# Graph network on one core: table stores reordered, four Q buffers, and a gather for the pad tile of each sweep

## The diff under test

- The first stage: Q gets four buffers instead of two, with `left_more` moved into `edge_keys`; SyncE stores the first chunks before the third part of `x` and before the span, relative and reset tables, which go between chunks 0 to 3. The clearing of the counts moves from GpSimd to ScalarE, that of `edge_keys` to the stage of normalization, the copies of the turned tables stand ahead of the copy of Q, and TensorE's products of chunk 0 ahead of the transposes of chunk 1.
- The stage of normalization: the factor table is stored ahead of all chunks, and VectorE's reciprocal of the factors comes after the second part of five and not the fourth.
- The sweeps: tile 831 is gathered, with 127 rows in the EdgeConv sweep and 126, 124 and 64 in the convolutions, and TensorE waits for it.

```diff
-        q_stored = [sem(f"q_stored{k}") for k in range(2)]
+        q_stored = [sem(f"q_stored{k}") for k in range(4)]
...
-        q_rows = rows[:, 0:2 * GROUP, :].rearrange("p (k t) d -> p k t d", k=2)
-        left_more = rows[:, 2 * GROUP:4 * GROUP, :].rearrange("p (k t) d -> p k t d", k=2)
+        q_rows = rows[:, :, :].rearrange("p (k t) d -> p k t d", k=4)
+        left_more = edge_keys[:, 0:CHUNK, :].rearrange("p a b -> p (a b)").rearrange("p (k t d) -> p k t d", k=2, t=GROUP)
...
-                    load_x(sp, 2)
-                    load_x(sp, 3)
-                    sp.wait_ge(tail_ready, 1)
...
-                    sp.dma_start(reset_tab.rearrange("(a q) e -> q a e", q=P), reset_bf).then_inc(stored[0], 16)
+                load_x(sp, 2)
                 for c in range(CHUNKS):
...
                     sp.dma_start(q_tab[c * CHUNK:c * CHUNK + n * P, :].rearrange("(t p) d -> p t d", p=P),
-                                 q_rows[:, k, 0:n, :]).then_inc(q_stored[k], 16)
-                    if c == 1:
+                                 q_rows[:, c % 4, 0:n, :]).then_inc(q_stored[c % 4], 16)
+                    if c == 0:
+                        load_x(sp, 3)
+                        sp.wait_ge(tail_ready, 1)
+                        sp.dma_start(x_all[0:N - TILES_X * P, TILES_X, :], x[TILES_X * P:N, :]).then_inc(x_landed[len(PIECES)], 16)
+                    if c == 4:
                         sp.dma_start(w2m[:, :], w2).then_inc(landed, 16)
...
                     sp.wait_ge(p2_made, c + 1)
                     ...                                    # the store of P
+                    if c == 0:
+                        ...                                # waits for span_stored, then loads lo_next and lo_pair
+                    if c == 1:
+                        ...                                # waits for table_turned, then loads lo_row
+                    if c == 2:
+                        ...                                # waits for rel_bf_ready, then stores rel_tab
+                    if c == 3:
+                        ...                                # waits for reset_ready, then stores reset_tab
...
                 def third_part(c):
+                    pool.memset(acc[:, c * CHUNK:c * CHUNK + n * P], -BIG)
                     pool.wait_ge(p1_made, c + 1)
...
-                    pool.memset(acc[:, c * CHUNK:c * CHUNK + n * P], -BIG)
-                    pool.memset(cnt[:, c * CHUNK:c * CHUNK + n * P], 0.0)
...
+                    if 2 <= s <= 4:
+                        table_copy((src_c, last_c, type_c)[s - 2], s - 1)
                     if 0 <= s - 1 < CHUNKS:
                         c = s - 1
...
-                        if c >= 2:
-                            act.wait_ge(q_stored[k], 16 * (c // 2))
+                        if c >= 4:
+                            act.wait_ge(q_stored[c % 4], 16 * (c // 4))
...
                     if s == 0:
+                        nc.scalar.activation(cnt, ident[0:R, None, :].to_broadcast([R, NP // P, P]), ACT.Copy, scale=0.0)
+                    if s == 1:
                         act.wait_ge(runs_ready, 1)
                         nc.scalar.activation(reset_bf, starts, ACT.Copy, scale=-BIG).then_inc(reset_ready, 1)
...
                         n = edges_of(i * SLOTS * GROUP + t) if isinstance(i, int) else P
+                        n = n or pads
                         if n:
...
         def rows_here(pe, s, k, t):
-            if isinstance(s, int) and not edges_of(s * GROUP + t):
-                return
...
-                    gather_rows(pool, q_tab, z_done)
+                    gather_rows(pool, q_tab, z_done, 127)
...
             def _(sp):
+                sp.wait_ge(spread_ready, 1)
+                with nc.allow_non_contiguous_dma("rows of 48 bytes"):
+                    sp.dma_start(fac_tab.rearrange("(t p) m -> p t m", p=P),
+                                 factor_parts.rearrange("p t c r -> p t (c r)")).then_inc(stored2[0], 16)
                 for c in range(CHUNKS):
...
-                    if c == CHUNKS // 2:
-                        sp.wait_ge(spread_ready, 1)
...
-                    if s == PARTS - 2:
+                    if s == 1:
                         dve.wait_ge(select_ready, 1)
                         nc.vector.reciprocal(factor, factor).then_inc(recip_ready, 1)
...
-                    gather_rows(pool, table, z_done)
+                    gather_rows(pool, table, z_done, (126, 124, 64)[layer])
```

More of the change, by code:

```diff
@@ L330, in _ @@
                     sp.dma_start(span_tab[0:COLS].rearrange("(a q) -> q a", q=P), lo_c).then_inc(span_stored, 16)
-                    load_x(sp, 2)
-                    load_x(sp, 3)
-                    sp.wait_ge(tail_ready, 1)
[L334 to L342, removed]
-                    sp.dma_start(reset_tab.rearrange("(a q) e -> q a e", q=P), reset_bf).then_inc(stored[0], 16)
+                load_x(sp, 2)
                 for c in range(CHUNKS):
-                    k, n = c % 2, width(c) // P
+                    n = width(c) // P
                     sp.wait_ge(q_taken, c + 1)
                     sp.dma_start(q_tab[c * CHUNK:c * CHUNK + n * P, :].rearrange("(t p) d -> p t d", p=P),
-                                 q_rows[:, k, 0:n, :]).then_inc(q_stored[k], 16)
-                    if c == 1:
+                                 q_rows[:, c % 4, 0:n, :]).then_inc(q_stored[c % 4], 16)
[4 more added lines that the diff above has]
+                    if c == 4:
                         sp.dma_start(w2m[:, :], w2).then_inc(landed, 16)
@@ L356, in _ @@
                                  p_parts[:, c % 4, 0:n, :, :]).then_inc(p_stored[c % 4], 16)
+                    if c == 0:
+                        with nc.allow_non_contiguous_dma("one value per tile"):
+                            sp.wait_ge(span_stored, 32)
+                            sp.dma_start(lo_next, span_tab[1:COLS + 1].rearrange("(a q) -> q a", q=P)).then_inc(span_landed, 16)
+                            sp.dma_start(lo_pair, span_tab[2 * GROUP:COLS + 2 * GROUP].rearrange("(a q) -> q a", q=P)
+                                         ).then_inc(span_landed, 16)
+                    if c == 1:
+                        sp.wait_ge(table_turned, 1)
+                        sp.dma_start(lo_row, span_tab[0:COLS].rearrange("(a n) -> a n", a=1)).then_inc(lo_row_landed, 16)
+                    if c == 2:
+                        with nc.allow_non_contiguous_dma("rows of 256 bytes"):
+                            sp.wait_ge(rel_bf_ready, 1)
+                            sp.dma_start(rel_tab.rearrange("(a q) e -> q a e", q=P), rel_bf).then_inc(stored[0], 16)
+                    if c == 3:
+                        with nc.allow_non_contiguous_dma("rows of 256 bytes"):
+                            sp.wait_ge(reset_ready, 1)
+                            sp.dma_start(reset_tab.rearrange("(a q) e -> q a e", q=P), reset_bf).then_inc(stored[0], 16)
                 sp.wait_ge(stored[0], 32)
                 sp.wait_ge(landed, 16 * (5 + LAYERS))
-                for k in range(2):
-                    sp.wait_ge(q_stored[k], 16 * ((CHUNKS + 1 - k) // 2))
                 for k in range(4):
+                    sp.wait_ge(q_stored[k], 16 * ((CHUNKS + 3 - k) // 4))
                     sp.wait_ge(p_stored[k], 16 * ((CHUNKS + 3 - k) // 4))
@@ L384, in _ @@
                 pool.memset(miss_bias[:, :], -1.0 / P)
-                pool.memset(edge_keys[:, :, 1], 0.0)
                 pool.drain().then_inc(consts_ready, 1)
@@ L561, in _ @@
                         act.wait_ge(pq_done, c + 1)
-                        if c >= 2:
-                            act.wait_ge(q_stored[k], 16 * (c // 2))
-                        nc.scalar.copy(q_rows[:, k, 0:n, :], banks[2 + k][:, 0:n * P].rearrange("p (t d) -> p t d", d=P)
+                        if c >= 4:
+                            act.wait_ge(q_stored[c % 4], 16 * (c // 4))
+                        nc.scalar.copy(q_rows[:, c % 4, 0:n, :], banks[2 + k][:, 0:n * P].rearrange("p (t d) -> p t d", d=P)
                                        ).then_inc(q_taken, 1)
@@ L595, in _, with turn_x, products @@
                 pe.wait_ge(consts_ready, 1)
+                def turn_x(s):
+                    n = width(s) // P
+                    pe.wait_ge(x_landed[piece_of(s)], 16)
+                    if s >= 2:
+                        pe.wait_ge(xt_copied, s - 1)
+                    for t in range(n):
+                        last = nc.tensor.transpose(banks[s % 2][:, t * P:(t + 1) * P], x_all[:, s * GROUP + t, :], ident[:, :])
+                    last.then_inc(x_turned, 1)
+                def products(c):
+                    k, n = c % 2, width(c) // P
+                    pe.wait_ge(xt_copied, c + 1)
+                    if c == 0:
+                        pe.wait_ge(w1_ready, 1)
+                    if c >= 2:
+                        pe.wait_ge(left_ready, c - 1)
+                        pe.wait_ge(q_taken, c - 1)
```

(19 more changed lines are left out.)

## The computation

```python
def _L0_gnn_ref(x, edge_index, W1, b1, W2, b2, gamma, beta):
    x_i, x_j = x[dst], x[src]
    feat = jnp.concatenate([x_i, x_j - x_i], axis=-1)
    m = mish(feat @ W1 + b1) @ W2 + b2
    agg = jax.ops.segment_max(m, dst, num_segments=N_NODES)
    ...                                     # mean and var over the nodes
    return (agg - mean) * jax.lax.rsqrt(var + BN_EPS) * gamma + beta

def rgcn_conv(x, src, dst, etype, W, root, bias):
    xw = jnp.einsum('nd,rdo->rno', x, W)
    seg = etype * n + dst
    counts = jax.ops.segment_sum(jnp.ones(src.shape, dtype=x.dtype), seg, num_segments=r * n)
    msg = xw[etype, src] * (1.0 / jnp.maximum(counts[seg], 1.0))[:, None]
    return jax.ops.segment_sum(msg, dst, num_segments=n) + x @ root + bias

x = _layernorm(x + _L0_gnn_ref(x, ...), axis=-1)
res = x @ res_w + res_b
h = res + relu(rgcn_conv(x, ..., W1, root1, b1))      # and twice more, from h
x = _layernorm(x + h, axis=-1)
```

## Baseline

| what | before |
|---|---|
| median of three runs | 4426.51 us (4423.05 to 4427.75) |
| profiled execution, its own time / its span | 4413.52 / 4411.9 us |
| TensorE, busy | 3246.3 us (74%) |
| GpSimd, busy | 3213.3 us (73%) |
| VectorE, busy | 2693.7 us (61%) |
| ScalarE, busy | 1487.8 us (34%) |
| gathers of Q rows, L757 | 831, 959 ns each |
| gathers of h rows, L757 | 2493, 948 ns each |
| 62 to 86 us (24 us): VectorE / GpSimd / TensorE busy | 19.55 / 16.04 / 11.78 us |
| 14 to 32 us: share of the DMA engines busy | 0.78 |
| factor store, issue to landing | 13.1 us |

### One profiled run, no edit

One profiled execution on the slowest core, in us unless ns is written; L12 is line 12 of the kernel. 1 busy time (PEld: TensorE's weight loads), 2 busy tenths in 40 slices (PEclk: granted clock), 3 DMA queues, 4 the chain that ended last, 5 costly groups with the idle time before them and its releaser, 6 DMA issues. The chain is left out here.

```text
span 4411.9 us, 94959 instructions
## 1 busy us (share of the span) xinstructions
PE 3246.3 (74%) x18290; PEld 2675.6 (61%) x18290; DVE 2693.7 (61%) x10870; ACT 1487.8 (34%) x4297; POOL 3213.3 (73%) x3411
## 2 busy tenths in 40 slices
PE   4888888888657777777767767777776777677676
PEld 3566656565456666666656656666665666566665
DVE  4788888888756666666644444444444555555555
ACT  3667666667522222222221111111111222222221
POOL 5777777777367777777767777777776777777775
PEclk7877888888778778878877787777777777877777
DMA  5433333333232222222222222222222222222222
GB/s 143 110 97 98 95 98 98 98 97 98 52 72 70 69 70 69 70 69 69 70 57 65 65 65 65 65 65 66 65 65 58 72 72 72 72 72 72 72 72 59
DMA packets 367433, 336.61 MB, mean 76 GB/s; under 512 B 165833, under 2 KB 299925, under 8 KB 367382
## 3 DMA queue, kind: packets, MB, share of 16 engines
q0 software_dynamic: 106368, 217.81, 19.2%
q1 hardware_dynamic: 259636, 117.56, 10.3%
q10 hardware_dynamic: 1378, 0.69, 0.1%
HBM read 303.21 MB, written 32.45 MB: 76 GB/s over the span
## 5 line engine op out<-in xcount | busy, mean ns | idle before, releaser
L757 POOL DMA_INDIRECT rows<-h_tab,idx_stage x2493 | 2364.1, 948 | 818.2 <-issue 670.9
L1256 PE MATMUL bank<-arena,rows 128*128 128x128 f32 x4992 | 1105.4, 335 | 864.4 <-DMA rows<-h_tab,idx_stage 821.7
L1256 PEld LDWEIGHTS bank<-arena,rows 128*128 128x128 f32 x4992 | 797.0, 217 | 1127.3 <-DMA rows<-h_tab,idx_stage 1005.4
L1278 PE MATMUL bank<-arena,w_all 128*128 128x128 f32 x4992 | 1015.1, 388 | 2.5 <-ACT arena L1318 2.5
L757 POOL DMA_INDIRECT rows<-q_tab,idx_stage x831 | 796.6, 959 | 258.3 <-issue 232.3
L1278 PEld LDWEIGHTS bank<-arena,w_all 128*128 128x128 f32 x4992 | 972.8, 299 | 6.1 <-ACT arena L1318 3.1
L776 ACT CAST idx_stage<-src_c 128x4 int32 (+1 forms) x832 | 159.0, 191 | 2375.5 <-PE bank L1256 2305.5
L1423 DVE TENSOR_TENSOR acc<-acc,bank 128x16 f32 x2496 | 429.7, 172 | 655.7 <-PE bank L1278 382.7
L1404 DVE TENSOR_SCALAR arena<-iota_row,arena 128x128 f32<-128x128 f32 x1664 | 483.3, 369 | 15.2
L1318 ACT COPY arena<-bank 128x512 f32<-128x512 f32 x624 | 360.8, 578 | 0.1
L876 PE MATMUL bank<-ident,rows 128*128 128x128 f32 x832 | 207.9, 325 | 148.3 <-DMA rows<-q_tab,idx_stage 126.4
(11 more groups left out here) (203 smaller groups left out, 3905.2 us busy)
## 6 DMA issues: line engine op xcount, KB each, us to landing
rows<-h_tab,idx_stage POOLq DMA_INDIRECT x2493
arena<-reset_tab SPq DMA_DIRECT2D x104, 256.0 KB
arena<-h_tab SPq DMA_DIRECT2D x416, 64.0 KB, 1.8
h_tab<-arena SPq DMA_DIRECT2D x209, 64.0 KB, 2.1
p_ring<-p_tab SPq DMA_DIRECT2D x832, 12.0 KB
arena<-fac_tab SPq DMA_DIRECT2D x832, 0.8 KB
rows<-q_tab,idx_stage POOLq DMA_INDIRECT x831
arena<-rel_tab SPq DMA_DIRECT2D x208, 48.0 KB
```

The costliest lines, as they stand in the source:

```text
L757: pool.indirect_dma_start(rows[0:n, t, :], None, table, bass.IndirectOffsetOnAxis(ap=idx_stage[0:n, t:t + 1], axis=0)).then_inc(row_landed ...
L1256: last = nc.tensor.matmul(banks[c][:, t * P:(t + 1) * P], rows[:, slot * GROUP + t, :], onehot[:, c, t, :], start=(t == 0), stop=True, ski ...
L1278: last = nc.tensor.matmul(banks[4 + q][:, 0:2 * GROUP * WINDOW].rearrange("p (t n) -> p t n", n=WINDOW), w_here[:, r * P:(r + 1) * P], z_s ...
```

## Forecast, written ahead of the run

In the first stage it saw waits for stores and buffers, with neither an engine nor the DMA engines full; gathers set a sweep's end. 11 + 5.4 - 6 = 10.4 us less than 4426.5 gave 4416 us, between 4405 and 4424.

## On the chip

The kernel needs nearly the same time, 0.33% less.

| | before | after |
|---|---|---|
| median (lowest to highest), four runs each | 4424.78 us (4422.97 to 4427.75) | 4407.91 us (4405.55 to 4412.45) |
| ratio, 95% interval | | 0.9967 (0.9952 to 0.9982) |
| profiled execution, time / span | 4413.52 / 4411.9 us | 4405.55 / 4403.9 us |

The change makes the kernel 0.33% faster, 14.6 us of 4424.8 by the ratio, with 8 to 21 us inside the interval. The two profiled executions differ by only 8.0 us: the one of before was some 10 us faster than the other executions of that kernel. So the total is taken from the timed runs, and the traces serve for the parts.

What follows compares the result with a forecast made beforehand.

Steps and rivals of the forecast that it cites:

- the normalization's: Normalization stage: storing the factor table first saves 8.0 us, VectorE's wait for GpSimd's maximum adds 2.6; net gain 5.4 us.
- the gain of the first stage: First stage: storing Q chunks as they come, with four Q buffers, removes most waits of ScalarE and GpSimd; 11 us gained.
- the loss of the pads: End of each of four sweeps: one more gather, 1.25 us plus 0.25 for landing more rows; 4 x 1.5 = 6 us lost.
- VectorE's work would hold the end of the stage: Last 24 us of the first stage: VectorE is busy for 19.6, so not all of ScalarE's 18.3 us comes back.
- unlikely case: First stage gives back only 2 us, pad rows from one address land 3 us late per sweep: 4436 us; slower 0.07.
- The early reciprocal: Normalization stage: VectorE waits after its second part for GpSimd's maximum, which runs 2.52 us; plus 2.6 us.

## Review

### Why the prediction was right in sum and wrong in its parts

The prediction was 4416 us, between 4405 and 4424, with 0.55 for faster by over 0.2%; measured were 4407.91 us and 0.33% faster. The direction held. Of the three terms the normalization's was right within 1.5 us; the gain of the first stage and the loss of the pads were both taken too small, by 6.3 us and by 4 to 6 us. That these two misses nearly cancel in the sum is luck.

**Main cause: the first stage, 17.3 us and not 11.** The kernel got faster because the first gather of Q rows starts at 73.5 us instead of 90.8. Two edits in that stage make it, four Q buffers and the early table copies:

| kernel | first gather | ScalarE waits for Q stores | TensorE waits for table copies |
|---|---|---|---|
| before | 90.8 us | 18.3 us | 16.9 us |
| four Q buffers alone | 83.2 | 0 | 11.9 |
| four buffers, SyncE's new order | 82.6 | 0 | 12.2 |
| the same, table copies early | 72.6 | 0.4 | 1.9 |
| after | 73.5 | 0 | 1.3 |
| after, table copies late | 85.9 | 0 | 13.7 |
| after, two Q buffers | 80.4 | 22.5 | 3.4 |

Added one after the other, the four buffers bring 7.6 us, SyncE's new order 0.6, and ScalarE's copies of the turned tables ahead of Q and P 10.0; the stage's other edits lose 0.9, about the scatter of such starts. Taken from the kernel after alone, the early copies are worth 12.5 us and the two further buffers 7.0. SyncE's order was tried only with the copies late, so what it is worth beside early copies stays open. The prediction put the whole gain down to four buffers and to Q stores that come as chunks come. It read ScalarE's wait of 18.3 us rightly, and rightly held that not all of it comes back. The step that failed was to leave out a second wait that the profile before shows in plain rows: TensorE stood 8.8, 4.8 and 3.3 us before the table transposes. ScalarE emptied their banks at the end of a step, TensorE's next chunk stood behind the transposes, and so each of three steps of the stage waited for the end of the last. A part of the 8.8 us was the wait for Q stores passed on, for with four buffers alone the three waits were 5.7, 2.9 and 3.3 us; the rest went only with the early copies. This wait can't be seen in how busy the engines are, and edits that name no store ended it. That VectorE's work would hold the end of the stage did not keep the stage at 80 us.

**The pad gathers cost about 10 to 12 us and not 6.** Taken away in all sweeps, they made the time 0.9942 of before instead of 0.9967, 11 us. Sweep by sweep, the means of the traces with these pads less those of the five without give +6.0 us in the EdgeConv sweep with 127 rows (1080.1 to 1083.2 us in four traces, 1073.1 to 1077.5 without), and +2.7, +2.6 and +1.1 in the convolutions with 126, 124 and 64, 12.4 us in all; the last is within the scatter. Measured only from the gather of ten rows to the sweep's end, the same traces give 6.1, 1.5, 1.8 and 0.8 us, 10.2 us in all.

The prediction gave each pad one slot of 1.25 us and 0.25 us for landing. For 126, 124 and 64 rows these 1.5 us are about right. The term failed for 127 rows, in the slot and in the landing: that gather keeps GpSimd 2.58 us, the rows are there 6.97 us after it starts, and TensorE waits 5.60 us. With the 127 exchanged for 126 the slow gather went to the first convolution, whose end grew to 24.9 us from the 18.8 without a pad, again 6.1 us more. After that wait TensorE works at a lower clock. Of its two levels, 1.2 and 2.4 GHz, the lower shows in two matmuls of 2.02 us where 1.08 had been. From the gather of ten rows to the end of the sweep the mean granted clock was 0.61 to 0.66 of full speed in the four traces with 127 rows, and 0.65 to 0.79 in the six without, so what the clock adds to the 6 us is not resolved. The prediction's unlikely case, pad rows that land 3 us late in each sweep, was right in kind for one sweep, but its reason, one address, was wrong: 126 rows from that address took GpSimd 1.00 us.

For the number of rows, the Trainium skill, page "DMA: Bandwidth & Descriptors", section "Why a DMA increments its semaphore by 16 and not by 1", says that a DMA is spread over the largest number of engines up to 16 that divides the slowest dimension on both of its sides: 1 for 127 partitions, and by that rule 14 for 126, 4 for 124 and 16 for 64. The traces agree in order: GpSimd's pad instruction took 2.58, 1.01, 1.32 and 0.94 us for 127, 126, 124 and 64 rows. The queue's traffic agrees too: around the gather of 127 rows the queue's packets took 6.0% of 16 engines' time for 9 us, an estimated 8.6 us or about one engine's whole time. Which engine took which rows was not read.

For the clock, the Trainium skill, page "TensorE: Matmul & The Clock Gate", section "What's actually happening", has the array run at 1.2 GHz when it has been idle and at 2.4 GHz when busy. By that rule a wait for rows costs more than its own length; this trace agrees, with 2.02 against 1.08 us behind a wait of 5.60.

**Normalization, 6.8 us and not 5.4.** This mechanism held, and only one term of it was mis-sized. The factor store had held up the chunk stores behind it; put back alone, it made ScalarE wait 7.70 us and the stage 6.7 to 8.2 us longer. The early reciprocal was charged with 2.6 us, since GpSimd's maximum had taken 2.52. With VectorE idle beside it the same maximum took 1.22 us, and VectorE waited 1.21: so 8.0 - 1.2 = 6.8 us.

The parts add up: 17.3 + 6.8 - 12.4 = 11.7 us, or 13.9 us with the pads at 10.2, both within the measured 8 to 21.

### What to carry to other kernels

Where a stage is a ring of engines, list every engine's longest waits and not the first engine's alone: ScalarE's 18.3 us for stores and TensorE's 16.9 us for banks, partly the same delay, gave 7.6 and 10.0 us back, and the order of the stores, which looked like the lever, gave 0.6 as long as the other wait stood. What another engine needs in order to go on (here a copy that frees PSUM banks) goes to the head of a step. A gather that is only padding should have a row count that is like the others, or none: 127 rows cost 2.6 us of GpSimd and 7 us to land, just where a sweep has nothing left to hide it behind.

### What the runs showed of the hardware

- An indirect gather of 128 rows of 512 bytes mostly takes GpSimd 0.94 to 0.95 us and the next starts 0.30 us later; ten rows take 0.88. The number of rows mostly matters little, but 127 takes 2.57 to 2.58 us in each of five traces that have it, and 124 takes 1.31 or 1.32.
- The same GpSimd operation on 128x392 float32 took 2.52 or 2.53 us with VectorE at work beside it (four traces) and 1.22 or 1.23 us with VectorE idle (six). Why was not tested.
- A store of rows of 48 bytes took 13.1 us to land from the middle of the chunk stores and 10.6 us ahead of them; its cost was less its own time than the 7.7 to 8.0 us for which stores behind it were late.
